# A third of the inverse's upper halves on GpSimd, and an image sort in one round with four buffers

### What is the reference?

```python
def _forward(x, ...):
    xh = x[:, :ch]                                   # half of the channels
    idx_h = jnp.argsort(xh, axis=-2)                 # image sort, down the columns
    xs = jnp.take_along_axis(xh, idx_h, axis=-2)
    idx_w = jnp.argsort(xs, axis=-1)                 # image sort, along the rows
    xs = jnp.take_along_axis(xs, idx_w, axis=-1)
    x = jnp.concatenate([xs, x[:, ch:]], axis=1)
    q1, k1, q2, k2, v = ...                          # convolutions of x
    idx = jnp.argsort(v.reshape(b, c, hw), axis=-1)  # row sort of 3136 values, payload q1, k1, q2, k2
    out1 = _reshape_attn(gat(q1), gat(k1), vs, temperature, True)
    out2 = _reshape_attn(gat(q2), gat(k2), vs, temperature, False)
    inv = jnp.argsort(idx, axis=-1)                  # the inverse: the row sort undone
    out1 = jnp.take_along_axis(out1, inv, axis=-1).reshape(b, c, h, w)
    out2 = jnp.take_along_axis(out2, inv, axis=-1).reshape(b, c, h, w)
    out = _conv1x1(out1 * out2, w_proj)
    r = jnp.take_along_axis(out[:, :ch], jnp.argsort(idx_w, axis=-1), axis=-1)
    r = jnp.take_along_axis(r, jnp.argsort(idx_h, axis=-2), axis=-2)
    return jnp.concatenate([r, out[:, ch:]], axis=1)
```

### What does the change do?

The image sort becomes one round over all four tiles, with input and output buffers apart from two pairs of sort buffers; the next tile is loaded and copied in while the present one is sorted, the stage before the turn is made in two halves of the columns and the stage behind it in two halves of the lines, and the turn is copied in two halves. The first convolution runs as one series beside tiles 1 to 3. In the inverse's second round (r = 1), `apart` splits the pieces of at least 256 pairs, about two to one; for the second part GpSimd forms lower + upper as int32 before VectorE's lower move and subtracts the new lower from it after, which gives the new upper. VectorE makes all lowers and the upper of the first part; ScalarE keeps only that first part, and copies the mask words lot by lot to PSUM banks 0 to 3, where VectorE reads them, in place of two SBUF buffers.

```diff
+B_END = 39984
@@ image sort
-        bin_ = take(st, XPN)
         bx = take(st, XPN)
-        bk = [take(st, N), take(st, N)]
+        bp, bq, bs = (take(st, N) for _ in range(3))
+        st = [2 * NWD * N]
+        br, bin_ = take(st, N), take(st, XPN)
+        HALF = H // 2
@@ b_sync
+            for u in range(U):
+                for i in range(2 * SI):
...
+                    if u + 1 < U and 6 <= i < 6 + UB:
+                        if i == 6:
+                            sp.wait_ge(b_first, u + 1)
+                        b_load(sp, u + 1, bin_, b_in, (i - 6,))
@@ b_scalar
+            def first(u):
+                act.wait_ge(b_in, 16 * UB * (u + 1))
+                if u:
+                    act.wait_ge(b_hi, 2 * SI * (u - 1) + SI)
+                nc.scalar.activation(img3(bp), bini, ACT.Copy).then_inc(b_first, 1)
...
+                    if i == SI:
+                        for h in range(2):
+                            if h == 0:
+                                act.wait_ge(b_mid, u + 1)
+                                act.wait_ge(b_cp, b_copied(u, 0) + SI)
+                            else:
+                                act.wait_ge(b_hi, q)
+                            w = slice(HALF * h, HALF * h + HALF)
+                            nc.scalar.activation(img3(br)[:, w, :], turned(bq)[:, w, :], ACT.Copy).then_inc(b_cp, 1)
...
+                    if u and i % 3 == 2:
+                        next(conv, None)
+                    if i == SI + 2 and u + 1 < U:
+                        first(u + 1)
@@ b_vector
+                    if i == SI - 1:
+                        exchange(rows, src, dst, mask, columns(0)).then_inc(b_mid, 1)
+                        last = exchange(rows, src, dst, mask, columns(1), b_mk)
+                    elif i == SI:
+                        if u:
+                            dve.wait_ge(b_xp, u)
+                        dve.wait_ge(b_cp, b_copied(u, 1) - 1)
+                        exchange(rows, src, dst, mask, lines(0))
+                        dve.wait_ge(b_cp, b_copied(u, 1))
+                        last = exchange(rows, src, dst, mask, lines(1), b_mk)
@@ inverse
+        UWORDS = psum[:, 0:4, :].rearrange("p k n -> p (k n)")
+        def apart(q, k):
+            first, second = [], []
+            for (base, nb, sb, j0, ng, sg, w, d), at, here in lot_rows(q, k):
+                total = nb * ng * w
+                n = 0
+                if total < 256:
+                    pass
+                elif nb > 2 or (nb == 2 and k):
+                    n = (nb + 1) // 3
...
+                elif nb == 1 and ng > 2:
+                    n = (ng + 1) // 3
...
+                elif nb == 1 and sg == 0:
+                    n = w // 3
...
+        def u_pool(pool):
+            def sums(i, k):
+                q = SR - 1 - i
+                if i:
+                    for j in ((k, 1 - k) if both_lots(q, k) else (k,)):
+                        pool.wait_ge(u_hi[j], i)
+                        pool.wait_ge(u_up[j], i)
+                rows = apart(q, k)[1]
+                for piece, _, here in rows:
+                    lo, hi = pair_views(words_of(uw), piece, NP)
+                    last = nc.gpsimd.tensor_tensor(packed_view(words_of(utmp), here, piece, NP), lo, hi, ALU.add)
...
+            def uppers(i, k):
+                pool.wait_ge(u_sm[k], i + 1)
+                pool.wait_ge(u_lo[k], LOWERS[k][i + 1])
+                rows = apart(SR - 1 - i, k)[1]
+                for piece, _, here in rows:
+                    lo, hi = pair_views(words_of(uw), piece, NP)
+                    last = nc.gpsimd.tensor_tensor(hi, packed_view(words_of(utmp), here, piece, NP), lo, ALU.subtract)
...
@@ u_scalar
+            def lot_words(i, k):
+                q = SR - 1 - i
+                act.wait_ge(u_wv, i + 1)
+                if i:
+                    act.wait_ge(u_hi[k], i)
+                    if both_lots(q, k):
+                        act.wait_ge(u_hi[1 - k], i)
+                to = word_at(q, k)
+                for lo, hi in mask_runs(q, k):
+                    last = nc.scalar.activation(UWORDS[:, to:to + hi - lo].bitcast(mybir.dt.int32), WEAVE[:, lo:hi], ACT.Copy)
+                    to += hi - lo
+                last.then_inc(u_mk, 1)
@@ u_vector
-                dve.wait_ge(u_mk, i + 1)
-                for k in (1, 0):
+                if r == 0:
+                    dve.wait_ge(u_mk, i + 1)
+                for n, k in enumerate((1, 0)):
+                    if r:
+                        dve.wait_ge(u_mk, 2 * i + n + 1)
+                        dve.wait_ge(u_sm[k], i + 1)
                     dve.wait_ge(u_cp[k], i + 1)
-                    parts = halves(SR - 1 - i, k)
-                    for rows in parts:
+                    lowers = [rows for rows in apart(q, k) if rows] if r else halves(q, k)
+                    for rows in lowers:
                         move(i, k, rows, 0).then_inc(u_lo[k], 1)
@@ u_tensor, weave
-                    pe.wait_ge(u_mk, i)
+                    pe.wait_ge(u_mk, 2 * i if r else i)
```

More of the change, by code:

```diff
@@ L858, in turned, with b_load, b_sync @@
             return v.rearrange("p (h w) -> p w h", w=W)
-        def b_load(sp, u, dst, loaded):
-            for b in range(UB):
+        def b_load(sp, u, dst, loaded, images=range(UB)):
+            for b in images:
                 sp.dma_start(dst[CS * b:CS * b + CS, :], xpad_u[u, b, 0:CS]).then_inc(loaded, 16)
[L864 to L869, removed]
+        def b_sync(sp, conv):
             count = [0] * 4
-            for d in range(2):
-                for s, (at, _, n) in enumerate(IMG_NET):
-                    q = d * SI + s
+            for u in range(U):
+                for i in range(2 * SI):
+                    d, s = divmod(i, SI)
+                    at, _, n = IMG_NET[s]
+                    q = 2 * SI * u + i
@@ L874, in b_sync @@
                     sp.wait_ge(b_mk, q + 1)
-                    sp.dma_start(img_masks[2 * u + d, :, at * W:(at + n) * W], masks[:, q % 4, 0:n * W]).then_inc(b_mst[q % 4], 16)
+                    sp.dma_start(img_masks[2 * u + d, :, at * W:(at + n) * W],
+                                 masks[:, q % 4, 0:n * W]).then_inc(b_mst[q % 4], 16)
                     count[q % 4] += 1
[L877 to L889, removed]
+                    if u == 1 and i == 2:
+                        sp.wait_ge(b_out, 16 * UB * 2)
@@ new lines, in b_sync @@
+                    if u and i % 3 == 2:
[4 more added lines that the diff above has]
+                        b_load(sp, u + 1, bin_, b_in, (i - 6,))
+                sp.wait_ge(b_xp, u + 1)
+                for b in range(UB):
+                    sp.dma_start(xpad_u[u, b, 0:CS], bx[CS * b:CS * b + CS, :]).then_inc(b_out, 16)
+            for _ in conv:
@@ L911, in unpaired, with b_bufs @@
             return runs
[L913 to L925, removed]
+        def b_bufs(d, s):
+            a, b = (bp, bq) if d == 0 else (br, bs)
+            return (a, b) if s % 2 == 0 else (b, a)
@@ new lines, in b_copied, with b_scalar @@
+        def b_copied(u, d):
+            return (2 * SI + 2) * u + (SI + 2) * d
+        def b_scalar(act, conv):
+            def first(u):
[3 more added lines that the diff above has]
+                nc.scalar.activation(img3(bp), bini, ACT.Copy).then_inc(b_first, 1)
+            first(0)
+            for u in range(U):
+                for i in range(2 * SI):
+                    d, s = divmod(i, SI)
+                    q = 2 * SI * u + i
+                    if i == SI:
[7 more added lines that the diff above has]
+                            nc.scalar.activation(img3(br)[:, w, :], turned(bq)[:, w, :], ACT.Copy).then_inc(b_cp, 1)
+                    act.wait_ge(b_cp, b_copied(u, d) + s)
+                    if i == 0:
+                        act.wait_ge(b_first, u + 1)
+                    if q:
@@ L926, in b_scalar @@
                         act.wait_ge(b_hi, q)
-                    src, dst = bk[s % 2], bk[1 - s % 2]
-                    runs = unpaired(rows, H)
-                    for i, (lo, hi) in enumerate(runs):
+                    src, dst = b_bufs(d, s)
+                    runs = unpaired(IMG_NET[s][1], H)
+                    for lo, hi in runs:
                         ins = nc.scalar.activation(dst[:, W * lo:W * hi], src[:, W * lo:W * hi], ACT.Copy)
@@ L942, in b_scalar, with exchange, side @@
+                act.wait_ge(b_hi, 2 * SI * (u + 1))
+                act.wait_ge(b_cp, b_copied(u + 1, 0))
+                act.wait_ge(b_out, 16 * UB * (u + 1))
+                nc.scalar.activation(bxi, turned(bs), ACT.Copy).then_inc(b_xp, 1)
+            for _ in conv:
                 pass
         def b_vector(dve):
[L945 to L949, removed]
+            def exchange(rows, src, dst, mask, part, marked=None):
+                def side(buf, piece, k):
+                    return part(pair_views(buf, piece, W)[k])
+                for piece, at in rows:
```

(118 more changed lines are left out.)

31 lines of the change are left out of this document (23 added, 8 removed).

### What does the profiler show before the change?

One profiled execution on the slowest core, in us unless ns is written; L12 is line 12 of the kernel. 1 busy time (PEld: TensorE's weight loads), 2 busy tenths in 40 slices (PEclk: granted clock), 3 DMA queues, 4 the chain that ended last, 5 costly groups with the idle time before them and its releaser, 6 DMA issues. The chain is left out here.

```text
span 14667.1 us, 122865 instructions
## 1 busy us (share of the span) xinstructions
PE 6666.8 (45%) x42108; PEld 2740.9 (19%) x42108; DVE 13553.5 (92%) x10505; ACT 7056.6 (48%) x6343; POOL 5884.3 (40%) x3844
## 2 busy tenths in 40 slices
PE   4888826660027437426625714814833014433310
PEld 2444412220012112112112211201211002111100
DVE  4888878999999999999999999999999999989978
ACT  0000023455665665565575565566566555444543
POOL 0000000266666666666666666666666630000000
PEclk9999968885569668758857857956966557666655
DMA  1555532200001001001001000100100011221232
GB/s 46 140 139 147 147 84 63 58 28 12 12 12 46 17 12 41 22 12 36 27 12 36 28 12 31 32 12 26 37 12 12 34 33 50 90 66 56 79 76 67
DMA packets 342597, 696.90 MB, mean 48 GB/s; under 512 B 71006, under 2 KB 275007, under 8 KB 331127
## 3 DMA queue, kind: packets, MB, share of 16 engines
q1 hardware_dynamic: 337398, 673.49, 16.9%
q10 hardware_dynamic: 4544, 15.26, 0.4%
HBM read 479.77 MB, written 208.74 MB: 47 GB/s over the span
## 5 line engine op out<-in xcount | busy, mean ns | idle before, releaser
L1215 DVE COPY_PREDICATED arena<-psum,arena 128x2048 f32<-128x2048 uint32 (+22 forms) x2464 | 4033.8, 1705 | 80.3 <-ACT psum L1172 79.1
L1224 DVE COPY_PREDICATED arena<-psum,arena 128x2048 f32<-128x2048 uint32 (+22 forms) x2464 | 3988.0, 1686 | 1.1
L1020 PE MATMUL psum<-arena,wt 128*32 128x448 f32 x31360 | 3173.5, 566 | 1201.4 <-DMA arena<-xpad 695.8
L1137 POOL TENSOR_TENSOR arena<-arena 128x512 int32<-128x512 int32 (+23 forms) x1280 | 2038.4, 1594 | 3011.1 <-DVE arena L1204 3006.0
L1123 POOL TENSOR_TENSOR arena<-arena 128x512 bf16<-128x512 f32 (+23 forms) x1280 | 1932.5, 1511 | 3034.0 <-SPq L270 2833.4
L1160 ACT ACTIVATE arena<-arena 128x2048 f32<-128x2048 f32 (+23 forms) x1280 | 3032.4, 2372 | 69.4 <-DVE arena L1224 36.4
L1180 ACT ACTIVATE masks<-psum 128x512 fp8e4<-128x512 f32 (+25 forms) x1256 | 917.6, 731 | 3450.0 <-DVE arena L1224 3448.0
L1129 POOL TENSOR_TENSOR arena<-arena 128x512 int32<-128x512 int32 (+23 forms) x1280 | 1970.8, 1541 | 0.0
L1020 PEld LDWEIGHTS psum<-arena,wt 128*32 128x32 f32 x31360 | 1040.1, 114 | 3337.4 <-issue 2278.9
L1434 PE MATMUL psum<-ident,arena 128*112 128x128 f32 x896 | 196.9, 385 | 2402.7 <-ACT arena L1353 1850.5
L1204 DVE TENSOR_TENSOR arena<-arena 128x512 f32<-128x512 f32 (+23 forms) x1280 | 1174.6, 920 | 99.6 <-POOL arena L1129 99.1
(11 more groups left out here) (132 smaller groups left out, 7640.7 us busy)
## 6 DMA issues: line engine op xcount, KB each, us to landing
arena<-xpad SPq DMA_DIRECT2D x896, 108.5 KB, 2.4
arena<-simd SPq DMA_DIRECT2D x416, 210.0 KB, 4.2
arena<-simd SPq DMA_DIRECT2D x416, 196.0 KB, 4.2
xpad<-arena SPq DMA_DIRECT2D x8, 1924.0 KB, 8.1
arena<-in_x SPq DMA_DIRECT2D x8, 1568.0 KB, 7.9
x3d<-arena SPq DMA_DIRECT2D x8, 1568.0 KB, 5.2
prodd<-arena SPq DMA_DIRECT2D x8, 1568.0 KB, 5.5
arena<-prodd SPq DMA_DIRECT2D x8, 1568.0 KB, 13.9
```

Of the source, the lines that this page charges most:

```text
L1020: last = nc.tensor.matmul(psum[C * b:C * b + C, n % C_BANKS, 0:CROWS * W], wt[:, g, C * w:C * w + C], cx[i % 2][b][:, y0:y0 + CROWS, x0:x0 ...
L1137: last = nc.gpsimd.tensor_tensor(hi, packed_view(stmp, here, piece, 1), lo, ALU.subtract)
L1215: last = nc.vector.copy_predicated(lo, wide_mask(q, k, piece, here), hi)
L1224: last = nc.vector.copy_predicated(hi, wide_mask(q, k, piece, here), packed_view(ptmp, here, piece, NP))
```

### What were the times without the change?

| | |
|---|---|
| time, median of three runs | 14668.06 us |
| time of the profiled execution | 14668.92 us |
| span of the profile | 14667.1 us |
| VectorE (DVE) busy | 13553.5 us, 92% |
| ScalarE (ACT) busy | 7056.6 us, 48% |
| TensorE (PE) busy | 6666.8 us, 45% |
| GpSimd (POOL) busy | 5884.3 us, 40% |
| DVE image sort L961 and L956, 1930 to 2790 us | 470.8 us and 243.6 us |
| DVE inverse L1702 and L1700, both rounds | 984.1 us and 977.2 us |

### What did the forecast say?

VectorE was taken to bound both the image sort and the inverse's second round. The terms summed as 14668 - 75 (image sort) - 87 (inverse) = 14506 us, with a range of 14445 to 14570 us.

### Faster or slower?

Run time went down by 1.3%.

The changed kernel takes 14473.91 us (median of four runs, 14471.10 to 14478.37) against 14668.12 us: a ratio of 0.9868, 95% interval 0.9851 to 0.9885, so 194 us less. 14506 us was predicted, with a range from 14445 to 14570.

A forecast was written before the change was run, and what follows sets the result against it.

The forecast's parts named there:

- The bound: In the image sort and the inverse's second round, VectorE is the limit: busy 168 and 200 us of 200 us windows.
- Image sort: In the stretch from 1939 to 2758 us, the change was to save about 75 us together.
- around the tiles: Between image sort tiles, four waits for ScalarE of some 85 us in all were to shrink by 70 us.
- half of each turn: In the image sort, half of each middle turn, about 6.4 us each, was to run beside the split stage: 12 us.
- Inverse: In the inverse's second round, from 13083 to 14001 us, the change was to save about 87 us together.
- The moved work: In the inverse's second round, upper elements leaving VectorE were to save 129 us, and about 150 fewer instructions 14 us.
- The share of 28%: In the inverse's second round, about 28% of the upper elements were to leave VectorE, by the diff's rules.
- The base: In the inverse's second round, VectorE's two nearly equal moves were taken as some 460 us each before the change.
- masks read from PSUM: In the inverse's second round, masks from PSUM with GpSimd running were to slow VectorE's moves by 4%, +31 us.
- new waits: In the inverse's second round, a chain across engines and the single PSUM buffer were to add 25 us.
- GpSimd fits at a third: In a full inverse stage, GpSimd's passes were to take 9.5 us against about 11.9 us left on VectorE.
- The way to the other side: In all 78 inverse stages, the chain is exposed by 4 us: +312 us, ending about 14793 us; chance of slower 0.03.

### Why was the prediction right?

The forecast was 162 us less and the kernel became 194 us faster. The main cause is that VectorE, which bounds both stretches, stood idle 142.0 us in the image sort before and only 40.1 us after, and in the second inverse round lost 136.6 us of upper moves and got back only 37.6 us of waits.

**The bound.** I said that VectorE sets the time in both stretches. Right: in the image sort its idle time fell by 102 us and the stretch with the first wait by 104 us, and with GpSimd's share of the inverse cut from a third to 27%, its moves grew by 28 us and the kernel by 22 us.

**Image sort, -75 us said, about -104 us measured.** This is the term that was mis-sized. I counted 70 of some 85 us around the tiles, 12 us for half of each turn of the image between the two sort directions and 5 us back for the halves (which makes 77, and not the 75 that I wrote). The stretch from the first mask to the row sort fell by 85.8 us, and the first wait in front of it by 18.1 us (29.2 to 11.1). The turns were the step that fell shortest: I took half of each as still bare, but the stage behind the turn is also made in two halves, so the second half copy runs beside its first half. With whole turns put back alone the stretch was 19 us longer, net, against the 7 us that I had counted. The 85 us around the tiles were the first wait of 29.2 us and three waits of 18.7 to 18.9 us at the boundaries between tiles. The three vanished wholly and the first fell by 18 us, so 74 us went and not 70. With the next tile copied in only behind the turn out of the present one, 8.9 us of each boundary came back; the other 10 us are put down to the closed round, which no run brought back alone. With the first load put back behind the rounds in front, the first wait was 29.4 us again. I had no term for two more: the waits for mask stores fell from 15.5 to 9.3 us, and from the start of the last mask to the row sort the changed kernel takes 21.3 us in place of 25.4. A remaining 8 us lie ahead of the image sort in code that was not changed; three kernels reached the same instruction there at 1571, 1576 and 1587 us, so they are drift and no gain.

**Inverse, -87 us said, -92.5 us measured.** The moved work was said to give 129 + 14 us; it gave 130 us, by the kernel in which VectorE makes all uppers with the masks in PSUM (966.2 us of moves) against the changed one (836.2 us). The share of 28% was right (136.6 of 485.1 us of upper moves left VectorE). The base was not: I took some 460 us for each of the two moves where the rows have 489.1 and 485.1 us, and the round begins at 13057 us and not at 13083. I charged 31 us for masks read from PSUM with GpSimd beside. That was wrong: with masks in PSUM and no GpSimd the moves took 966.2 us where they took 974.2 us before (960.4 against 955.2 us of busy time without overlaps), and GpSimd changed a move of 2048 elements from 2433 to 2440 ns. The slower moves of the row sort have another cause, which was not looked for; its mask is read as one 32-bit word for four elements. I charged 25 us of new waits; they were 38 us, of which 22 came with the single buffer, without any work on GpSimd, and 16 with GpSimd's share. That -87 lies so near -92.5 is in part luck: 31 us charged for nothing stood against 13 us too much for the moved work and 13 us too little for the waits.

**GpSimd fits at a third.** Right, and closely so: at a third the round took 933 us, at 36% 938, at two fifths 972 and at half 1050 us.

**The way to the other side.** I named a chain exposed by 4 us in each of 78 stages, 312 us in all. At a third it was not: VectorE waited 2.4 us in all for GpSimd's sums. With half of the pieces given to GpSimd it waited up to 4.0 us, 63 times, 189.9 us in all, and the kernel took 14589.0 us. The stronger way I did not see: had the masks stayed in SBUF, the same third on GpSimd would have made the kernel 14923.8 us, slower than before even with the new image sort. VectorE's lower moves took 929.6 us there in place of 487.7 us and GpSimd's passes 1044.5 us in place of 567.0 us. So the masks in PSUM are what lets the two engines work side by side, and I had booked them as a cost. The Trainium skill, page "SBUF — State Buffer", section "Who interferes with whom", says that a VectorE instruction with two SBUF inputs contends with a GpSimd instruction that reads SBUF; these runs agree.

### What carries over to other kernels?

Before GpSimd is given part of a VectorE-bound stage, count the SBUF inputs of the VectorE instructions that will run beside it: with mask and data both in SBUF, sharing a third made the second inverse round 1388.1 us where it was 1024.0 us unshared; with the mask in PSUM it was 933.1 us. Size the share by the chain and not by busy time alone: at two fifths GpSimd was still busy only 697 of 972 us, and VectorE already waited. A short serial step between two stages can be hidden from both sides, by splitting the stage in front and the stage behind it: four turns that left 25.8 us of waits left 4.4 us, for 3.3 us more work.

### What did the hardware show?

GpSimd and VectorE, with every operand in SBUF, stretched each other's instructions without a wait between them in the trace: 512 int32 elements took GpSimd 3.58 us in the sum pass in place of 1.27 us, while ScalarE's copies beside them kept their time (276.9 against 276.0 us). And code that no change touched shifted by up to 16 us from one profiled kernel to another, which is as much as some of the effects here; stretches of the trace told them apart where the medians could not.
